# A wait of VectorE for gathered rows ahead of the first experts' low-half weights

## What was changed

VectorE waits on two semaphores before it makes the low half of the first expert. `xg_loaded[0]` counts the gathers of tile 0, `xg_loaded[1]` those of tile 1, 16 for each gather, and SUB is 2: so all four gathers must have landed.

```diff
             dve.wait_ge(wabT_done, 1)
             dve.tensor_copy(wabT[:, :], bank[2][0:K * NT, 0:P]).then_inc(wabT_ready, 1)
 
+            dve.wait_ge(xg_loaded[0], 16 * SUB)
+            dve.wait_ge(xg_loaded[1], 16 * SUB)
             split_low(0)
 
             def split(j, u, half):
```

## The computation

```python
# scan: y_t = tanh(a) * y_(t-1) + b * x_t, along the sequence
x = _layernorm(x + y @ w_out.T + b_out)
# experts, over the 4096 tokens
probs = softmax(xf @ router_w.T)
top_w, top_i = top_k(probs, 2);  top_w /= sum(top_w)
h = gelu(einsum('nc,ech->enh', xf, w1))      # 256 -> 1024
y = einsum('enh,ehc->enc', h, w2)            # 1024 -> 256
x = _layernorm(x + einsum('ne,enc->nc', comb, y))
```

## The kernel as it stood

| what | value |
|---|---|
| median of 3 runs | 581.69 us |
| the profiled execution's own time | 581.67 us |
| its span in the trace | 579.9 us |
| TensorE busy | 466.6 us (80%) |
| VectorE busy | 338.1 us (58%) |
| GpSimd busy | 341.1 us (59%) |
| ScalarE busy | 247.8 us (43%) |

### Profiler output for the unedited kernel

How to read it: one execution, slowest core, us unless ns; L and a number is a source line. 1 busy time by engine, 2 the same in 40 slices (tenths; PEclk the granted TensorE clock), 3 DMA queues, 4 the chain that set the end, 5 groups by cost and what they waited for, 6 DMA issues and landing times.

```text
span 579.9 us, 12792 instructions
## 1 busy us (share of the span) xinstructions
PE 466.6 (80%) x3913; PEld 409.8 (71%) x3914; DVE 338.1 (58%) x617; ACT 247.8 (43%) x387; POOL 341.1 (59%) x279
## 2 busy tenths in 40 slices
PE   3887787051399989999999999999999999999200
PEld 2676567041288878888888888888888888888100
DVE  2899996898189985534535445354353453543082
ACT  2365466945086763324334243332332433423154
POOL 6244545115718888776766767677677676764332
PEclk9988977555599999999999999999999999999655
DMA  4876959900322354534534446344354454541578
GB/s 135 300 234 206 316 171 373 350 1 2 91 55 38 59 88 69 91 67 73 81 72 74 71 74 89 66 76 76 72 81 73 73 81 72 78 70 20 93 229 297
DMA packets 88794, 67.28 MB, mean 116 GB/s; under 512 B 45688, under 2 KB 84416, under 8 KB 88768
## 3 DMA queue, kind: packets, MB, share of 16 engines
q1 hardware_dynamic: 62544, 38.84, 24.0%
q0 software_dynamic: 16128, 18.93, 21.8%
q10 hardware_dynamic: 10096, 9.19, 4.7%
HBM read 35.17 MB, written 22.32 MB: 99 GB/s over the span
## 4 chain that ended last, share of the span: by engine, by line
PE 58%; DVE 20%; DMA 6%; POOL 5%; issue 5%; ACT 2%; ACTq 1%; SPq 1%; DVEq 0%; POOLq 0%
PE bank L602 10%; PE bank L603 9%; PE bank L604 9%; PE bank L620 9%; PE bank L621 9%; PE bank L622 9%; DVE wbuf L812 5%; DVE arena L773 3%; POOL arena L468 3%; DVE stats L789 2%; POOL xs_rows L491 2%; DMA arena<-arena 2%; DVE fstats L993 2%; DMA arena<-xh_rows,idx 1%; DMA xs_rows<-arena,idx 1%
## 5 line engine op out<-in xcount | busy, mean ns | idle before, releaser
L602 PE MATMUL bank<-arena,wbuf 128*128 128x256 f16 x576 | 158.3, 275 | 24.5 <-DMA arena<-arena 23.4
L980 DVE TENSOR_SCALAR arena<-arena,hs 128x512 f16<-128x512 f32 x144 | 70.6, 490 | 173.2 <-ACT arena L728 170.1
L491 POOL DMA_INDIRECT xs_rows<-arena,idx x72 | 120.2, 1669 | 80.8 <-ACT arena L737 62.5
L603 PE MATMUL bank<-arena,wbuf 128*128 128x256 f16 x576 | 158.2, 275 | 0.0
L604 PE MATMUL bank<-arena,wbuf 128*128 128x256 f16 x576 | 158.2, 275 | 0.0
L620 PE MATMUL bank<-wbuf,arena 128*128 x576 | 157.0, 273 | 1.0 <-ACT arena L737 1.0
L621 PE MATMUL bank<-wbuf,arena 128*128 x576 | 157.0, 273 | 0.0
L622 PE MATMUL bank<-wbuf,arena 128*128 x576 | 157.0, 273 | 0.0
L728 ACT ACTIVATE arena<-bank,unz 128x512 f32<-128x512 f32 x144 | 98.8, 688 | 94.9 <-PE bank L604 94.1
L982 DVE SCALAR_TENSOR_TENSOR arena<-arena,hs 128x512 f16<-128x512 f32 x144 | 108.3, 752 | 5.1
L468 POOL DMA_INDIRECT arena<-xh_rows,idx x72 | 80.5, 1119 | 35.1 <-issue 33.3
(11 more groups left out here) (144 smaller groups left out, 426.0 us busy)
## 6 DMA issues: line engine op xcount, KB each, us to landing
wbuf<-L_ffn_w SPq DMA_DIRECT2D x16, 1024.0 KB, 6.1
xs_rows<-wbuf ACTq DMA_DIRECT2D x17, 256.0 KB, 5.7
wbuf<-L_attn_x SPq DMA_DIRECT2D x16, 256.0 KB, 3.7
xh_rows<-wbuf ACTq DMA_DIRECT2D x16, 256.0 KB, 6.4
wbuf<-xs_rows SPq DMA_DIRECT2D x8, 512.0 KB, 4.6
out<-wbuf SPq DMA_DIRECT2D x8, 512.0 KB, 3.2
arena<-xh_rows,idx POOLq DMA_INDIRECT x72, 2.8
arena<-arena SPq DMA_TRANSPOSE x72, 3.3
```

The costliest lines, as they stand in the source:

```text
L491: nc.gpsimd.indirect_dma_start(out=xs_rows, out_offset=bass.IndirectOffsetOnAxis(ap=idx[:, 2, j * SUB + q:j * SUB + q + 1], axis=0), in_=y ...
L602: pe.matmul(o, w_hi, x_hi, start=(dc == 0), stop=False)
L603: pe.matmul(o, w_hi, x_lo, start=False, stop=False)
L980: dve.tensor_scalar(hi, g[:, q, :], hs[:, 0:1], None, ALU.mult).then_inc(hh_done, 1)
```

## On the chip

Faster: a run takes 1.0% less time than it did.

The kernel takes 575.34 us (median of 6 runs, 574.64 to 577.55) against 581.67 us (6 runs of before beside it). The ratio is 0.9898 with a 95% interval of 0.9882 to 0.9915, which is 4.9 to 6.9 us gained.

What follows compares the result with a forecast made beforehand. The prediction took TensorE's late start, behind a held first gather, as the loss, and TensorE as the limit afterwards. Starting at about 148.4 instead of 154.16 gains 5.7 us: 581.7 - 5.7 = 576.0 us, range 574.6 to 580.6.

Steps and rivals of the forecast that it cites:

- the gather was held by VectorE: First gather, 9.59 us against a median of 0.95: read as held off while VectorE does its four low-half operations.
- its own start-up: Rival at the first gather: the 9.59 us are its own, giving 584.4 us; slower by over 0.2% had chance 0.17.
- The sum: Path through four gathers, landing and two low-half operations: TensorE starts at about 148.4 instead of 154.16, 5.7 us gained.
- the chain of four gathers with its landing: Gathers of tiles 0 and 1 on GpSimd: the fourth starts at about 140.9 and lands 2.8 us later, at 143.7.
- the transposes of tile 0 would be done before the low half: Ahead of the first expert matmul: transposes done near 145.5, before two low-half operations end at 148.3.
- nothing later takes the gain back: After TensorE's start: it is the limit, 100.00 us busy in 100 us, so the 5.7 us gained should stay.
- the rows of tile 1 belong on the path: Before the low half: all four gathers of tiles 0 and 1 come first, the fourth landing at 143.7.

## Looking back

### Why the prediction was right, and where it was off

**The main cause.** Before, GpSimd's first gather and VectorE's four low-half operations ran side by side, and the gather was held for as long as VectorE worked: it took 9.59 us. The rows of tile 0, and TensorE behind them, came late by that. The wait keeps VectorE still until the rows have landed, and the gather then takes 1.30 us, 8.29 less. From the end of that gather to the first expert matmul it is 10.57 us instead of 7.44, since the path now goes through three more gathers and two low-half operations. So the first expert matmul begins 12.78 us after the last routing copy instead of 17.93: 5.15 us gained. The ratio of the timed runs, 0.9898 (0.9882 to 0.9915), is 4.9 to 6.9 us.

**That the gather was held by VectorE, not by its own start-up: right, and shown.** With the wait moved behind the first expert's low half, so that two of the four operations stayed beside the gather, it took 5.05 us. With the operations cut into sixteen short ones without a gap, lasting 10.67 us, it took 11.13. With both waits at a place where they hold nothing it took 9.58, and the kernel the time of before (ratio 1.0001). In these three and in the kernel before it ended 1.16 to 1.18 us after VectorE's stretch. ScalarE's weight conversions ran beside the gather in each of them; in the kernel with two operations the gather ended in the middle of one, and in the one with sixteen 4.44 us after the last. The Trainium skill, page "SBUF — State Buffer", section "SBUF: two separate sides", says that VectorE and GpSimd share a pair of ports, that whichever starts first has it for its whole instruction while the other is blocked, and that an operation of VectorE with two inputs in SBUF can take it, but only against an instruction of GpSimd that reads SBUF. The traces agree that VectorE holds the gather up, and that a gather that had started 0.23 us before VectorE was not held (0.94 us); that it is these ports no run here shows. By the end of an instruction the held gather should have got through after the first operation of about 2.28 us, and it waited for all four, and for the whole row of sixteen.

**The sum: right in its order, its gain 0.55 us too large.** The prediction had the fourth gather start 3.77 us after the first, at 0.95 us each with 0.30 between them; it was 4.09 us, since the first takes 1.30 even when VectorE is quiet. From the start of the fourth gather to the start of the low half it was 3.02 us where 2.8 had been taken for the landing. Two operations took 4.6 us as forecast. From the first gather to the first expert matmul that makes 11.87 us instead of the forecast 11.27 (17.03 before). The step that was mis-sized is the chain of four gathers with its landing, by 0.54 us.

**That the transposes of tile 0 would be done before the low half: right.** They let the next gather go at 144.15 us, and TensorE's wait ended with VectorE at 147.08.

**That nothing later takes the gain back: right.** From the first expert matmul to the end of the span it was 425.7 us before and 425.8 us after. The second expert's low half ended 16.3 us after the first gather began (15.9 forecast), and added no wait of TensorE.

**That the rows of tile 1 belong on the path: not weighed.** The prediction took the wait for tile 1 as given. With the wait for tile 0 alone the time from the last routing copy to the first expert matmul fell by a further 2.78 us in the profile, to 10.00, and the kernel took 573.70 us (ratio 0.9858, 0.9825 to 0.9891). So 2.8 us of the new path was a wait that TensorE's start did not need.

**What the measured 6.3 us between the medians hold beyond 5.15.** In the profiled execution the last routing copy began at 134.30 us with the change and at 136.23 before. That lies ahead of the change. The five other variants have 136.05 to 137.02 there, among them the one with the same two instructions at a place where they hold nothing. One profile of the change does not tell whether this repeats; 5.15 us lies within the interval of the timed runs. By the path alone the kernel would take 581.67 - 5.15 = 576.5 us, 1.2 us more than the measured median. That the forecast of 576.0 came within 0.7 us of it rests in part on this remainder, which no run explains, and so on luck.

**Open.** Why this gather waits for the whole stretch is not settled. With the change two later gathers met the same four operations without a gap between them and took 1.34 and 1.96 us: they ended at 145.49 and 147.75, within a microsecond of the end of one operation (about 144.6 and 146.9, by 9.14 / 4 for each), while VectorE worked on to 151.46. The kernel before shows the same at later low halves (130 to 245 us, VectorE and GpSimd):

```profile
174.03 4.61 DVE L941 SCALAR_TENSOR_TENSOR wbuf<-wbuf,ws 128x2048 f16<-128x2048 f32 x2
183.64 4.60 DVE L941 SCALAR_TENSOR_TENSOR wbuf<-wbuf,ws 128x2048 f16<-128x2048 f32 x2
...
174.85 3.04 POOL L491 DMA_INDIRECT xs_rows<-arena,idx  x1 [13.33 <-ACT arena L737]
...
184.25 2.55 POOL L468 DMA_INDIRECT arena<-xh_rows,idx  x1 [0.30 <-issue]
```

The gather at 184.25 met two operations 0.61 us after they began and ended at 186.80, before their end at 188.24. The transfer of line 491, which writes result rows out, did so too, after GpSimd had stood idle for 13.33 us. So neither these operations alone, nor where in the first of them a transfer begins, nor (as far as a transfer of another line shows it) idle time of GpSimd before it tells the held gather from the others. It is not that it is the first of the execution either, since with one more gather ahead of it it still took 9.52 us.

### What to carry to other kernels

Where GpSimd starts a gather that the next stage waits for, look at what VectorE does in the same microseconds: a row of 9.59 us where the median of 72 is 0.95 was a gather held up, and it ended just after VectorE's stretch. A wait that keeps a long VectorE stretch behind that gather can pay even though it puts a part of the stretch on the path: here the hold was 8.29 us, and what came onto the path, three more gathers and two of the four operations, took 3.13 us more than before. Wait for no more than the rows that the next step needs: here the second of the two waits cost 2.8 us in the profile.

### What the runs showed of the hardware that was not expected

- Cutting VectorE's operations to a quarter did not let the held gather through: 11.13 us beside 10.67 us of sixteen operations, 9.59 beside 9.12 us of four, 5.05 beside 4.59 us of two.
- The same operations held other transfers of GpSimd for less than their whole stretch: in the kernel before, a gather that met two of them (4.60 us) took 2.55 us and ended 1.44 us before they did.
- A gather that was already 0.23 us under way when VectorE started was not held (0.94 us).
- The first gather of an execution took 0.35 us more than the others (1.30 against 0.95 us) where VectorE was quiet.
